# Gate vectors of a four-block transformer, spread over 128 partitions by transfers through device memory in place of products with a matrix of ones

## The edit

The eight diagonals, products and copies go. At step 4 TensorE transposes the 32 gate columns (128 x 32, f32) once, ScalarE copies the 32 x 128 result into `GROW`, and SP stores it to device memory (`g_scr`, 16 KB). In steps 8 to 15 SP loads one gate per step from there into all 128 partitions (256 KB written each, the same 2 KB read for every partition). VectorE waits for that load where it waited for the copy. The matrix `ONES` and its fill on GpSimd go, and so does VectorE's wait before the first top-16 item, since `DIAG` shared that memory.

```diff
-GATE_AT = [4, 10, 12, 16, 20, 24, 28, 36]
+AT_GATE_ROWS, AT_GATES = 4, 8
...
+        g_scr = nc.dram_tensor("g_scr", (len(GATES) * B, C), f32, kind="Internal").ap()
...
-        ONES = sb("ONES", [PT, PT])
+        GROW = sb("GROW", [len(GATES) * B, C])
...
@@ TensorE
-                for n, g in enumerate(GATE_AT):
-                    if q == g + 1:
-                        pe.wait_ge(filled, FILLS["ONES"])
-                        pe.wait_ge(set_dve, DVES[f"diag{n}"])
-                        i = a_new(("gate", n))
-                        since(pe, a_drained, i - 3)
-                        pe.matmul(a_bank[i % 4][:, :], ONES[:, :], DIAG[:, n % 2, :, :].rearrange("p a b -> p (a b)"),
-                                  start=True, stop=True).then_inc(a_filled, 1)
+                if q == AT_GATE_ROWS:
+                    pe.wait_ge(set_dve, DVES["scales"])
+                    i = a_new(("gates",))
+                    since(pe, a_drained, i - 3)
+                    pe.transpose(a_bank[i % 4][0:len(GATES) * B, 0:C], GCOL[:, :, :].rearrange("c n b -> c (n b)"),
+                                 IDF[:, :]).then_inc(a_filled, 1)
@@ ScalarE
-                for n, g in enumerate(GATE_AT):
-                    if q == g + 1:
-                        i = a_next(("gate", n))
-                        act.wait_ge(a_filled, i + 1)
-                        act.activation(GATE[:, n, :, :], a_bank[i % 4][:, :].rearrange("p (b c) -> p b c", b=B),
-                                       ACT.Copy).then_inc(a_drained, 1)
+                if q == AT_GATE_ROWS:
+                    i = a_next(("gates",))
+                    act.wait_ge(a_filled, i + 1)
+                    act.activation(GROW[:, :], a_bank[i % 4][0:len(GATES) * B, 0:C], ACT.Copy).then_inc(a_drained, 1)
@@ VectorE
-                if not i0:
-                    dve.wait_ge(a_filled, A_OF["gate", len(GATES) - 1] + 1)
...
-                    dve.wait_ge(a_drained, A_OF["gate", gate] + 1)
+                    dve.wait_ge(gate_loaded[gate], 16)
...
-            def diag(n):
-                if n >= 2:
-                    dve.wait_ge(a_filled, A_OF["gate", n - 2] + 1)
-                dve.tensor_tensor(DIAG[:, n % 2, :, :], IDF[:, None, :].broadcast_to([C, B, C]),
-                                  GCOL[:, n, :][:, :, None].broadcast_to([C, B, C]), ALU.mult).then_inc(set_dve, 1)
@@ SP
+                if q == AT_GATE_ROWS:
+                    sp.wait_ge(a_drained, A_OF["gates",] + 1)
+                    sp.dma_start(g_scr, GROW[:, :]).then_inc(gate_rows, 16)
+                n = q - AT_GATES
+                if 0 <= n < len(GATES):
+                    sp.wait_ge(gate_rows, 16)
+                    sp.dma_start(GATE[:, n, :, :], g_scr[n * B:(n + 1) * B, :][None, :, :].broadcast_to([PT, B, C])
+                                 ).then_inc(gate_loaded[n], 16)
```

More of the change, by code:

```diff
@@ L243 @@
          (AT_BIAS, "bias"), (CTN_AT - 3, "cstat"), (CTN_AT, "ctxn")]
-STEPS += [(g, f"diag{n}") for n, g in enumerate(GATE_AT)]
 STEPS += [(c + 1, f"rest_{l}") for l, c in enumerate(CTX_AT)] + [(c + 3, f"part3_{l}") for l, c in enumerate(CTX_AT)]
 DVES = {name: i + 1 for i, (_, name) in enumerate(sorted(STEPS, key=lambda e: e[0]))}
-FILLS = {name: i + 1 for i, name in enumerate(("BRAW", "V", "MP", "ONES", "VC", "HALF"))}
+FILLS = {name: i + 1 for i, name in enumerate(("BRAW", "V", "MP", "VC", "HALF"))}
 PROJ_OF = {PHASES[p]["att"]: p for p in range(len(PHASES)) if "att" in PHASES[p]}
@@ L334, in build @@
         TKF = TK[:, :, :, :].rearrange("p a b c -> p (a b c)")
-        DIAG = TKF[:, 0:2 * B * C].rearrange("p (n b c) -> p n b c", n=2, b=B)
         MKU = TKF[0:2, 2 * B * C:2 * B * C + LC].bitcast(u8)
@@ L376, in build @@
             sem(n) for n in ("filled", "cond_exp", "set_dve", "dve_step", "pool_step"))
-        ctx_part2 = sem("ctx_part2")
+        ctx_part2, gate_rows = sem("ctx_part2"), sem("gate_rows")
+        gate_loaded = [sem(f"gate_loaded{n}") for n in range(len(GATES))]
         ctx_k_dma = [sem(f"ctx_k_dma{l}") for l in range(len(CONTEXT))]
@@ L1291, in setup @@
                     bias_parts()
-                for n, g in enumerate(GATE_AT):
-                    if q == g:
-                        diag(n)
                 if q == CTN_AT - 3:
@@ L1357, in _ @@
             fill(MP[:, :, :, :], 0.0)
-            fill(ONES[:, :], 1.0)
             fill(VC[:, :, :, :, :], 1.0)
```

## The computation

```python
mod = (cond_global @ adaLN_W + adaLN_b)[:, None, :]            # block 0; block 1 takes silu(mod) @ w_ada + b_ada
sh_msa, sc_msa, g_msa, sh_x, sc_x, g_x, sh_mlp, sc_mlp, g_mlp = jnp.split(mod, 9, axis=-1)
...
x = x + g_msa * self_out
...
x = x + g_x * cross
...
return x + g_mlp * mlp_out
```

## Baseline

| what | value |
|---|---|
| median of three runs | 1243.79 us |
| profiled execution: own time, span of the core | 1242.94 us, 1241.1 us |
| PE, DVE, ACT busy, share of the span | 84%, 74%, 60% |
| stretch 85 to 135 us: PE, DVE, ACT busy; granted clock; DMA share | 47.59, 41.10, 32.93 us; 1.00; 0.47 |
| stretch 135 to 235 us: PE, DVE, ACT busy; granted clock; DMA share | 97.61, 84.67, 70.87 us; 1.00; 0.25 |
| SP's load of 256 KB of queries (`QS<-q_scr`), median from issue to landing | 3.2 us |
| first reading of a gate (L1109) | at 157.9 us |

### Profiler output for the unedited kernel

The page is one execution under the profiler, slowest core; times in us unless marked ns, Lnnn a source line. Parts: engine busy times, 40 slices in busy tenths (PEclk is TensorE's granted clock), DMA queues, the critical chain, the costliest instruction groups (busy, mean ns, idle before and its releaser), DMA issues.

```text
span 1241.1 us, 23947 instructions
## 1 busy us (share of the span) xinstructions
PE 1037.4 (84%) x7960; PEld 461.8 (37%) x7988; DVE 913.6 (74%) x3561; ACT 749.7 (60%) x1364; POOL 184.9 (15%) x380
## 2 busy tenths in 40 slices
PE   4889999999998888855567676899899999889996
PEld 2422232322345456533233434454322222224544
DVE  5678898876455566798988898567698999955632
ACT  2166677776777676732224242567758787887772
POOL 2000010000011111123332332112100000001100
PEclk9589999999998898966657777899979999999997
DMA  6535322130223232601100010214321211203100
GB/s 182 187 71 159 117 81 68 48 113 19 61 77 98 84 116 91 199 17 60 40 21 18 10 52 10 72 60 127 104 86 60 76 62 36 78 29 106 48 10 17
DMA packets 83796, 92.16 MB, mean 74 GB/s; under 512 B 5788, under 2 KB 73563, under 8 KB 83547
## 3 DMA queue, kind: packets, MB, share of 16 engines
q1 hardware_dynamic: 83387, 90.11, 23.3%
q10 hardware_dynamic: 288, 0.52, 0.2%
HBM read 55.94 MB, written 38.19 MB: 76 GB/s over the span
## 4 chain that ended last, share of the span: by engine, by line
PE 57%; DVE 26%; ACT 5%; issue 4%; POOL 4%; DMA 1%; SPq 0%; POOLq 0%; ACTq 0%; DVEq 0%; another core or an unknown queue 0%
PE o_bank L530 13%; PE d_bank L442 7%; PE a_bank L503 5%; DVE V L1029 4%; PE a_bank L633 4%; PE d_bank L655 3%; DVE TK L1065 3%; PE a_bank L489 3%; DVE TK L1060 3%; PE d_bank L540 3%; ACT P L800 3%; DVE V L1050 3%; DVE XN L1132 2%; DVE V8B L1055 2%; PE a_bank L460 2%
## 5 line engine op out<-in xcount | busy, mean ns | idle before, releaser
L800 ACT ACTIVATE P<-a_bank 128x512 f32<-128x512 f32 (+1 forms) x832 | 448.6, 598 | 251.6 <-PE a_bank L508 87.7
L1026 DVE CUSTOM_DVE_ANT_0 JUNK<-d_bank,SHARE 128x512 bf16<-128x512 f32 x256 | 163.7, 686 | 37.3 <-PE d_bank L442 30.5
L1029 DVE TENSOR_REDUCE V<-d_bank 128x1 f32<-128x512 f32 x256 | 159.6, 682 | 13.2 <-PE d_bank L442 12.7
L442 PE MATMUL d_bank<-KS,QS 64*128 64x512 bf16 x512 | 143.7, 410 | 27.7 <-DVE V L1029 16.4
L530 PE MATMUL o_bank<-P,V 128*9 128x512 f32 (+1 forms) x1536 | 154.3, 500 | 0.2 <-ACT OTS L815 0.2
L1386 POOL CAST MP<-V 128x16 bf16<-128x16 f32 x112 | 32.2, 288 | 684.2 <-DVE V L1026 229.4
L1035 DVE TENSOR_REDUCE V<-d_bank 128x4 f32<-128x308 f32 x192 | 82.4, 472 | 63.9 <-PE d_bank L451 62.9
L489 PE MATMUL a_bank<-QS,KS 64*128 64x512 bf16 x512 | 118.9, 385 | 2.8 <-ACT P L800 2.3
L808 ACT ACTIVATE MTS<-a_bank 128x512 bf16<-128x512 bf16 x112 | 67.6, 603 | 79.1 <-PE a_bank L460 78.8
L442 PEld LDWEIGHTS d_bank<-KS,QS 64*128 64x128 bf16 x512 | 35.0, 93 | 169.1 <-DVE V L1029 68.9
L815 ACT ACTIVATE OTS<-o_bank 128x512 f32<-128x512 f32 x112 | 67.8, 606 | 47.2 <-PE o_bank L530 45.4
(11 more groups left out here) (155 smaller groups left out, 1677.7 us busy)
## 6 DMA issues: line engine op xcount, KB each, us to landing
QS<-q_scr SPq DMA_DIRECT2D x112, 256.0 KB, 3.2
q_scr<-PARTS SPq DMA_DIRECT2D x28, 384.0 KB, 2.5
KS<-k_scr SPq DMA_DIRECT2D x32, 256.0 KB, 3.6
q_scr<-PARTS SPq DMA_DIRECT2D x28, 256.0 KB, 3.0
KS<-kw_scr SPq DMA_DIRECT2D x16, 256.0 KB, 4.5
q_scr<-PARTS SPq DMA_DIRECT2D x28, 128.0 KB, 3.4
k_scr<-PARTS SPq DMA_DIRECT2D x8, 384.0 KB, 2.8
W<-in_wts SPq DMA_DIRECT2D x8, 320.0 KB, 4.5
```

The lines of the kernel that those rows point to most:

```text
L442: mm = pe.matmul(o[:, :], query_of(n, h)[:, qt * PT:qt * PT + PT], key_of(n, h), start=True, stop=True)
L800: act.activation(P[0:KP, i % 2, h, :], a_bank[t % 4][0:KP, :], ACT_EXP, scale=SCALE).then_inc(a_drained, 1)
L1026: mm = dve.tensor_tensor_reduce(JUNK[:, c % 2, :], ps[:, :], MASKN[:, qt, :], 1.0, LOW, ALU.add, ALU.max, o)
L1029: mm = dve.tensor_reduce(o, ps[:, :], AX.X, ALU.max)
```

## Timing with the edit

New time over old: 0.9961, so close to no change.

| | before | after |
|---|---|---|
| median, 22 runs each | 1242.82 us (1240.93 to 1249.60) | 1238.01 us (1234.75 to 1244.16) |
| ratio after to before | | 0.9961, 95% interval 0.9949 to 0.9973 |
| profiled execution: own time, span | 1242.94 us, 1241.1 us | 1234.75 us, 1233.0 us |

The kernel is 4.8 us faster. The profiled execution of the kernel after was the fastest of its 22, so the 8.1 us between the two spans overstate the gain.

A forecast was written before the change was run, and what follows sets the result against it. TensorE was taken to bound block 0's self-attention (85 to 235 us). 6.9 us of products less 0.3 for the transpose and 0.6 for maxima-paced steps gave 6.0 us, 1243.8 to 1237.8 us, range 1233.5 to 1242.3.

The forecast's parts named there:

- The main cause: Self-attention of block 0, 85 to 235 us: TensorE sets the pace; its eight products with the ones leave the path.
- the main term: Block 0 self-attention: eight TensorE products at 0.86 us each, 6.9 us off the path that sets the end.
- VectorE and ScalarE, not counted: Block 0 self-attention: VectorE loses 5.5 us of diagonals, ScalarE 4.8 us of copies; neither counted as gain.
- What comes in: On the block 0 self-attention path: one transpose, about 0.3 us, and a copy on ScalarE.
- The transfers, not counted: SP's queue, about 105 to 140 us: eight gate loads, 2 MB, 3.2 us each to land; nothing counted.
- The strongest way to the other side: SP's queue: gate loads delay row maxima and query loads in two items, 10 us lost, 1248 us; slower 0.06.

## Review

### Why the prediction was right

**The main cause.** Eight f32 products of TensorE left the path that sets the end of the first self-attention. With these products put back, and of each only a copy of one column on ScalarE, the kernel took 1242.47 us against 1242.22 before the change (ratio 1.0001). The length of the self-attention, from ScalarE's copy of the result of its first item (item 0) to that of its last (item 15), rose from 235.35 to 241.36 us, where the kernel before has 241.67. The mechanism and the way it was argued were right: TensorE was busy 145.2 of 150 us, its matmuls made up almost the whole chain of waits, and all eight products were on it with 0.86 us each, before the change and when they were put back.

**The size of the main term.** The prediction had 8 x 0.86 = 6.9 us, less 0.6 for steps in which VectorE's maxima set the pace. Measured, putting the products back cost 6.0 us of that length, 0.75 for each, so 0.9 us is what the other waits kept. The chain shows where: without its product one step went from 3.98 to 3.23 us, and its next pair of score products, which wait for banks that VectorE drains, took 0.42 us instead of 0.32. Four of the eight products lost 0.10 us in this way, the last one 0.47.

On the cost of a product: the chain shows 0.86 us for 512 columns in f32. The Trainium skill, page "FP8 and Floating Point Precision", section "TensorE Precision Notes", counts four passes for true f32. If a pass takes one cycle for each of the 512 columns, four take 0.853 us at 2.4 GHz, an estimate by that page, and the trace, at a granted clock of 1.00, agrees.

**VectorE and ScalarE, not counted.** Right in size for the first self-attention. Putting VectorE's eight diagonals back alone, 5.5 us of work, made it 0.46 us longer (235.81 and 235.80 against 235.35 us); VectorE had idle time to put them in. Cut off behind the last item of this self-attention, the kernel with and without them took 327.86 and 327.96 us. ScalarE's copies were not tried alone. Between items 7 and 8 the kernel before takes 14.50 us, and 14.26 or 14.27 after the change, with the products back and with the diagonals back; neither brings these 0.24 us back, so they are what is left for the copies, or for parts that act only together. 6.01 of products, 0.46 of diagonals and 0.24, less 0.37 for what came in, make the 6.34 us.

**What comes in.** 0.3 us was set for the transpose. From item 0 to item 1 the kernel before takes 21.03 us, the kernel after 20.53, and the one with products back 21.40; the last differs from the kernel before by 0.37 us, for the transpose and its copy. The size is about right, its make-up is not: the transpose itself holds TensorE up by 0.1 us, and the scores behind it then start 0.46 us after the pair before them instead of 0.23, since they wait for a bank of ScalarE's ring.

**The transfers, not counted.** Right, although a gate load took 5.7 us to land instead of the 3.2 supposed; that was a median over the whole run, and two query loads of the same size in the busy part, 94 to 130 us, took 5.1 us already before the change. Doubling the loads raised the rate between 88 and 150 us from 172 to 206 GB/s, and the self-attention stayed at 235.36 us. The strongest way to the other side, a queue that holds up the row maxima, did not happen: their issue began 0.03 us after ScalarE had written them, 10.17 us ahead of the copy of the next result (item 3's), and no wait of TensorE there is put down to a transfer.

**From 6.3 us to 4.8.** The forecast was 6.0, the first self-attention gained 6.34, the medians differ by 4.8 (5.9 and 6.6 in two later sets of runs). That the time forecast, 1237.8 us, lies 0.2 us from the measured 1238.01 is luck: it was reckoned from a median of three runs, 1243.79, which is 1.0 us above that of 22 runs, 1242.82, and the gain came out 1.2 us smaller. The prediction took it for granted that what the first 330 us gain arrives at the end. It arrives only up to what the later stretches do. The fastest runs before and after differ by 6.2 us (1240.93 and 1234.75). But the 16 items that follow, with the same program, took 111.2 to 117.2 us after the change, longest at a granted clock of 0.86 instead of 0.92; 3.1 of these 6 us lie between two traces of one and the same kernel, half of the gain. With the diagonals put back whole runs were 4.1 and 4.6 us slower than without them, while runs cut off behind the first self-attention were not; so a change of 0.5 us early in the program can be followed by a loss of 4 us later. Against the 22 runs of the result, 1238.01 us, the loss is 2.4 us, so its size is uncertain. Why the later stretches fell out that way more often for that kernel stays open: both its traces, 1236.24 and 1236.22 us, are among its fastest runs. Nor does the granted clock over whole runs settle it: in the first set the two fastest runs with the diagonals had 0.899 and 0.900 and the three slowest 0.887 to 0.889, in the second the fastest had 0.893 and the others 0.889 to 0.897.

### What to carry to other kernels

Where one engine is busy throughout and the chain of waits runs through its instructions, an instruction taken off it is worth nearly its length on the chain (0.75 of 0.86 us here), and work taken off the second busiest engine is worth little (0.46 of 5.5 us). Small vectors can be spread over the partitions by transfers, as long as they are issued long before they are read: gate 0 was issued at 94.4 us and read at 153.6, so 5.7 us to land did not matter. The Trainium skill, page "DMA: Bandwidth & Descriptors", section "Rules for kernel authors", advises just that, to issue early and wait late, and the trace agrees. To judge a gain below one per cent, compare landmarks of the stretch that was changed: in three traces of the kernel after they repeat to 0.02 us, where its timed runs spread over 9 us.

### What the runs showed of the hardware

- The first self-attention repeats to 0.04 us between executions (235.33, 235.35, 235.35, 235.36 with doubled loads, 235.32 in the kernel cut off behind it), at a granted clock of 1.00. The 16 items behind it, at 0.86 to 0.92, vary by up to 6 us for the same program; what follows them takes 801.9 to 803.2 us in all eight traces of whole kernels.
- Eight loads, each of the same 2 KB for all 128 partitions, landed in 5.7 us at the median (3.9 to 7.8), in a stretch in which the transfer engines moved up to 397 GB/s; the same loads doubled landed in 5.7 us too.
- An engine busy 84% of a stretch (VectorE, 126.5 of 150 us after the change) took up 5.5 us more work for 0.46 us of time.
